# Two tile loads issued ahead of the weight loads, and router scores as column products inside the shared expert's first group

**Profiler page.** One profiled execution on the slowest core, in us unless ns is written; L12 is line 12 of the kernel. 1 busy time (PEld: TensorE's weight loads), 2 busy tenths in 40 slices (PEclk: granted clock), 3 DMA queues, 4 the chain that ended last, 5 costly groups with the idle time before them and its releaser, 6 DMA issues. The chain is left out here.

```text
span 788.3 us, 11992 instructions
## 1 busy us (share of the span) xinstructions
PE 699.5 (89%) x3832; PEld 467.1 (59%) x3833; DVE 491.9 (62%) x885; ACT 384.9 (49%) x859; POOL 328.2 (42%) x310
## 2 busy tenths in 40 slices
PE   7799999997999969999995778898898897958886
PEld 5578888886666646666664656565565573423444
DVE  1656666664411114444215778888988988996786
ACT  0466666664322113233222666766856755211965
POOL 0012211110175303322231068878878887631336
PEclk9999999997999989999999799999999998979999
DMA  9993000000021261111114202202202202000003
GB/s 257 311 426 152 0 0 0 0 1 1 2 42 22 48 197 41 40 47 47 41 40 108 96 8 88 95 1 95 95 0 95 96 0 96 0 1 0 1 2 94
DMA packets 28837, 52.91 MB, mean 67 GB/s; under 512 B 10975, under 2 KB 23683, under 8 KB 26627
## 3 DMA queue, kind: packets, MB, share of 16 engines
q1 hardware_dynamic: 20067, 47.62, 17.9%
q0 software_dynamic: 8736, 4.85, 2.5%
HBM read 42.75 MB, written 9.60 MB: 66 GB/s over the span
## 5 line engine op out<-in xcount | busy, mean ns | idle before, releaser
L495 POOL TENSOR_TENSOR arena<-arena 128x904 f32<-128x904 f32 x64 | 124.9, 1952 | 66.7 <-DVE arena L1272 59.2
L1272 DVE TENSOR_TENSOR_SCAN arena<-ps,arena 128x452 f32<-128x452 f32 x128 | 133.6, 1087 | 11.7 <-POOL arena L495 4.5
L795 ACT ACTIVATE ps<-arena,sh_w 128x448 f32<-128x448 f32 x128 | 79.2, 632 | 95.1 <-DVE arena L1272 94.7
L1575 PE MATMUL ps<-arena,work 128*128 x176 | 83.1, 596 | 0.0
L570 ACT ACTIVATE work<-ps,work 113x113 f32<-113x113 f32 x256 | 66.5, 386 | 30.6 <-DVE work L929 30.6
L1262 DVE TENSOR_TENSOR arena<-arena,ps 128x904 f32<-128x904 f32 x64 | 69.0, 1079 | 12.9 <-PE ps L1755 12.8
L434 POOL TENSOR_TENSOR xT<-work 128x452 f32<-128x452 f32 x16 | 15.1, 942 | 138.4 <-DVE work L918 138.4
L543 POOL DMA_INDIRECT answers_e<-work,slot_token x22 | 23.6, 1073 | 100.8 <-DVE work L1067 100.8
L527 POOL DMA_INDIRECT slots_in<-xn,slot x16 | 37.8, 2364 | 55.6 <-issue 55.6
L1768 PE MATMUL ps<-arena,const 128*128 128x452 f32 x80 | 40.0, 583 | 21.2 <-POOL arena L499 21.1
L1773 PE MATMUL ps<-arena,const 128*128 128x452 f32 x96 | 48.0, 628 | 10.8 <-POOL arena L495 10.8
(11 more groups left out here) (249 smaller groups left out, 1402.4 us busy)
## 6 DMA issues: line engine op xcount, KB each, us to landing
arena<-c_rows SPq DMA_DIRECT2D x8, 1808.0 KB, 6.4
arena<-in_ex_w SPq DMA_DIRECT2D x8, 1536.0 KB, 24.1
slots_in<-work SPq DMA_DIRECT2D x1, 2827.0 KB, 24.1
work<-slots_in SPq DMA_DIRECT2D x22, 128.5 KB, 2.0
xn<-answers_e SPq DMA_DIRECT2D x4, 448.0 KB
out<-resid SPq DMA_DIRECT2D x8, 224.0 KB
arena<-in_patches SPq DMA_DIRECT2D x3, 576.0 KB, 6.1
sh_w<-in_sh_w SPq DMA_DIRECT2D x1, 1536.0 KB, 12.0
```

Of the source, the lines that this page charges most:

```text
L495: pool.tensor_tensor(read[kp], state[kp], c_all[par][:, 2 * c:2 * c + 2, :].unsqueeze(2).broadcast_to([P, 2, KT, N]), ALU.mult)\
L795: act.activation(decay_ps(n)[:, :, 1:], delta[par].rearrange("p k (b s) -> p (k b) s", b=GB)[:, :, 1:], ACT.Exp, scale=a_neg[:, 2 * c + n: ...
L1272: dve.tensor_tensor_scan(state[kp][:, n].rearrange("p k s -> p (k s)"), decay_ps(n).rearrange("p q s -> p (q s)"), drive[kp][:, n].rearran ...
L1575: last = pe.matmul(ps[:, bank, :], xgT[par][:, k, :], arena[:, bass.ds(e * EW + at + k * HID, HID)], start=k == 0, stop=k == KT - 1)
```

**Timings so far.**

| What | Value |
|---|---|
| Median of three runs | 791.71 us (790.85 to 794.2) |
| Profiled execution, its own time | 790.3 us |
| Span of its trace | 788.3 us |
| Mean granted TensorE clock | 0.951 |
| TensorE matmul busy | 699.5 us (89%) |
| VectorE busy | 491.9 us (62%) |
| ScalarE busy | 384.9 us (49%) |
| GpSimd busy | 328.2 us (42%) |

**Computes.**

```python
h = h + attention(layernorm(h))
x_ = layernorm(h).reshape(16 * 113, 256)
logits = x_ @ router.T                      # 8 experts
onehot = one_hot(argmax(logits, axis=-1), 8)
# routed: only the chosen expert's answer counts
ye = (silu(x_ @ gate[e].T) * (x_ @ up[e].T)) @ down[e].T
# shared: every token
ys = silu(x_ @ w_gate_s.T) * (x_ @ w_up_s.T) @ w_down_s.T
h = h + onehot-chosen ye + ys
h = h + ssm(layernorm(h))
h = h + quantised_ffn(layernorm(h))
```

**Modification.** The loads of tiles 2 and 3 are issued behind `f_up`, ahead of the wait for the shared expert's last down product and of the weights. ScalarE's explicit table load ahead of the second layernorm's Ln is left out, and three rows of `xT2` are copied ahead of `turn_back(15)`. TensorE gets ten filler products (512 columns, bfloat16) in bank 6 ahead of the transposes; `turn2` of 4 to 7 stand ahead of the projection and 8 to 14 behind it; sixteen bank numbers replace a cycle of four. The separate scores are gone. The shared expert starts once 12 rows of `xT2` are there. In its first group stand: `turn2(15)` between gate 1 and up 1; ahead of gate 2 the scores as `pe_scores`, in which the router (padded to 32 columns) is the stationary operand and 452 tokens stream past, four groups of sequences in four column strips of the array; ScalarE's copy of them; four transposes (`pe_turn_scores`) between gate 2 and up 2; `pe_counts` between gate 3 and up 3. VectorE runs the router ahead of product 2 and the slots ahead of product 3.

```diff
-ROUTER_BANKS = (0, 1, 3, 4)
-TAIL_SEQS = 4
+ROUTER_BANKS = (0, 1, 3, 4) * 3 + (0, 1, 5, 0)
+BEFORE_BACK = 3
+TAIL_SEQS, BEFORE_PROJECT = 4, 8
+AHEAD_SEQS = 12
+ROUTED = 32
+WARM_TAIL = 10
...
-        router_w = sb("router_w", [P, KT, EXPERTS])
+        router_w = sb("router_w", [P, KT, ROUTED])
+        logitsT = e_gate[0][:, 0:4 * S]
...
                 sp.dma_start(raw_gu[:, n * FT:(n + 1) * FT, :], a[name]).then_inc(ffn_in, 16)
+            load_tile(2, 0, False)
+            load_tile(3, 1, False)
             sp.wait_ge(sdown_ps, 8)
...
-            with sp.Fori(0, (ETILES - 2) // 2) as i:
+            with sp.Fori(1, (ETILES - 2) // 2) as i:
...
-            act_rstd(act, 1, BUT_ONE_SEQS)
+            act_rstd(act, 1, BUT_ONE_SEQS, load=False)
+            for b in range(BEFORE_BACK):
+                turn_row(act, b)
             turn_back(B - 1)
...
         def act_shared(act):
+            for par in range(2):
+                gate(0, par)
+            act.wait_ge(logitsT_ps, 1)
+            act.activation(logitsT, ps[:, 7, 0:4 * S], ACT.Copy).then_inc(logitsT_ready, 1)
+            with act.Fori(1, (4 * HT) // 2) as i:
...
         def dve_router(dve):
-            dve.wait_ge(logits_ps, B)
+            dve.wait_ge(logits_ps, 1)
...
         def dve_shared(dve):
-                    if slots and m == 1:
+                    if route and m == 2:
+                        dve_router(dve)
+                    if route and m == 3:
                         dve_slots(dve)
...
+            for _ in range(WARM_TAIL):
+                pe.matmul(ps[:, 6, :], identb[:, :], identb[:, :].unsqueeze(1).broadcast_to([P, 4, P]), start=True, stop=True)
             for b in range(TAIL_SEQS):
                 pe_turn2(pe, b)
             turn_back(B - 1)
-            pe.wait_ge(moe_in, 32)
-            for b in range(TAIL_SEQS):
-                pe_score(pe, b)
+            for b in range(TAIL_SEQS, BEFORE_PROJECT):
+                pe_turn2(pe, b)
             project(B - 1)
+            for b in range(BEFORE_PROJECT, B - 1):
+                pe_turn2(pe, b)
+
+        def pe_scores(pe):
+            pe.wait_ge(xT2_ready, B)
             for k in range(KT):
+                for g in range(4):
+                    rows = slice(ROUTED * g, ROUTED * g + ROUTED)
+                    last = pe.matmul(ps[rows, 7, 0:4 * S], router_w[:, k, :], xT2[:, k, g * 4 * S:(g + 1) * 4 * S], start=k == 0,
+                                     stop=k == KT - 1, tile_position=(0, ROUTED * g), skip_group_check=True)
+            last.then_inc(logitsT_ps, 1)
+
+        def pe_turn_scores(pe):
+            pe.wait_ge(logitsT_ready, 1)
+            pe.wait_ge(resid1_ready, B)
+            for r in range(4):
+                last = pe.transpose(ps[0:S, 2, r * P:(r + 1) * P], logitsT[:, r * S:(r + 1) * S], ident)
             last.then_inc(logits_ps, 1)
...
         def pe_shared(pe):
-            pe.wait_ge(xT2_ready, B)
+            pe.wait_ge(moe_in, 32)
+            pe.wait_ge(xT2_ready, AHEAD_SEQS)
...
-                    if counts and m == 1:
-                        pe_counts(pe)
+                    if route and m == 1:
+                        pe.wait_ge(xT2_ready, B - 1)
+                    if route and m == 2:
+                        pe_scores(pe)
...
                         last.then_inc(done, 1)
+                        if route and done is sgate_ps:
+                            if m == 1:
+                                pe_turn2(pe, B - 1)
+                            if m == 2:
+                                pe_turn_scores(pe)
+                            if m == 3:
+                                pe_counts(pe)
```

More of the change, by code:

```diff
@@ L322, in build @@
         xn2_ready, xn2T_ps, xT2_ready = sem("xn2_ready"), sem("xn2T_ps"), sem("xT2_ready")
+        logitsT_ps, logitsT_ready = sem("logitsT_ps"), sem("logitsT_ready")
         logits_ps, route, chosen_ready, counts_ps, slots_ready = (sem("logits_ps"), sem("route"), sem("chosen_ready"),
@@ L613, in act_tokens, with turn_row, gate @@
                                ps[0:IMG, 4 + pair % 4, :].rearrange("p (b d) -> p b d", b=2), ACT.Copy).then_inc(img_ready, 1)
+        def turn_row(act, b):
+            act.wait_ge(xn2T_ps, b + 1)
+            act.activation(xT2[:, :, b * S:(b + 1) * S], ps[:, ROUTER_BANKS[b], 0:KT * S].rearrange("p (k s) -> p k s", k=KT), ACT.Copy).then_inc(xT2_ready, 1)
         def act_router(act):
-            for b in range(B):
+            for b in range(BEFORE_BACK, B):
                 if b == B - 1:
                     act_rstd(act, 2, ONE_SEQ, load=False)
-                act.wait_ge(xn2T_ps, b + 1)
-                act.activation(xT2[:, :, b * S:(b + 1) * S], ps[:, ROUTER_BANKS[b % 4], 0:KT * S].rearrange("p (k s) -> p k s", k=KT), ACT.Copy).then_inc(xT2_ready, 1)
+                turn_row(act, b)
         def act_shared(act):
-            with act.Fori(0, (4 * HT) // 2) as i:
-                n = 2 * i
+            def gate(n, par):
+                act.wait_ge(sgate_ps, n + par + 1)
+                act.wait_ge(sh_ready, n + par + 1)
+                act.activation(s_gate[:, par, :], ps[:, 3 + 2 * par, 0:4 * S], ACT.Silu).then_inc(sgate_ready, 1)
+            for par in range(2):
[3 more added lines that the diff above has]
+            with act.Fori(1, (4 * HT) // 2) as i:
                 for par in range(2):
-                    act.wait_ge(sgate_ps, n + par + 1)
-                    act.wait_ge(sh_ready, n + par + 1)
-                    act.activation(s_gate[:, par, :], ps[:, 3 + 2 * par, 0:4 * S], ACT.Silu).then_inc(sgate_ready, 1)
+                    gate(2 * i, par)
         def act_experts(act):
@@ L978, in dve_attention @@
             add_resid(B - 2)
+            dve.sem_inc(sh_ready, 2)
+            dve.sem_inc(sresid_ready, 2)
+            dve.sem_inc(ey_ready, 1)
             dve.wait_ge(stats_done, B + B - 1)
@@ L995, in dve_router @@
         def dve_router(dve):
-            dve.sem_inc(sh_ready, 2)
-            dve.sem_inc(sresid_ready, 2)
-            dve.sem_inc(ey_ready, 1)
-            dve.wait_ge(logits_ps, B)
+            dve.wait_ge(logits_ps, 1)
             q = Seq(dve, route)
-            q.step(dve.tensor_copy(logits, ps[0:S, 7, 0:B * EXPERTS].rearrange("p (b e) -> p b e", b=B)))
+            q.step(dve.tensor_copy(logits.rearrange("p (g r) e -> p g r e", r=4),
+                                   ps[0:S, 2, :].rearrange("p (r g e) -> p g r e", r=4, g=4)[:, :, :, 0:EXPERTS]))
             q.step(dve.tensor_reduce(rtop, logits, AX.X, ALU.max))
@@ L1041, in dve_shared, with group @@
         def dve_shared(dve):
-            def group(g, slots=False):
+            def group(g, route=False):
                 for m in range(HT):
-                    if slots and m == 1:
+                    if route and m == 2:
+                        dve_router(dve)
+                    if route and m == 3:
                         dve_slots(dve)
@@ L1053, in group @@
                     dve.tensor_tensor(r, ps[0:S, pair, :].rearrange("p (b d) -> p b d", b=2), r, ALU.add).then_inc(sresid_ready, 1)
-            group(0, slots=True)
+            group(0, route=True)
             with dve.Fori(1, 4) as g:
@@ L1332, in _ @@
             dve_clips(dve)
-            dve_router(dve)
             dve_shared(dve)
@@ L1483, in pe_attention @@
             turn_back(B - 1)
-            pe.wait_ge(moe_in, 32)
-            for b in range(TAIL_SEQS):
-                pe_score(pe, b)
+            for b in range(TAIL_SEQS, BEFORE_PROJECT):
+                pe_turn2(pe, b)
             project(B - 1)
-        def pe_score(pe, b):
-            pe.wait_ge(xT2_ready, b + 1)
+            for b in range(BEFORE_PROJECT, B - 1):
+                pe_turn2(pe, b)
+        def pe_scores(pe):
+            pe.wait_ge(xT2_ready, B)
             for k in range(KT):
-                last = pe.matmul(ps[0:S, 7, b * EXPERTS:(b + 1) * EXPERTS], xT2[:, k, b * S:(b + 1) * S], router_w[:, k, :],
-                                 start=k == 0, stop=k == KT - 1, skip_group_check=True)
+                for g in range(4):
[8 more added lines that the diff above has]
+                last = pe.transpose(ps[0:S, 2, r * P:(r + 1) * P], logitsT[:, r * S:(r + 1) * S], ident)
             last.then_inc(logits_ps, 1)
@@ L1501, in pe_turn2 @@
             for k in range(KT):
-                last = pe.transpose(ps[:, ROUTER_BANKS[b % 4], k * S:(k + 1) * S], xn2[:, b, k * P:(k + 1) * P], ident[0:S, 0:S])
+                last = pe.transpose(ps[:, ROUTER_BANKS[b], k * S:(k + 1) * S], xn2[:, b, k * P:(k + 1) * P], ident[0:S, 0:S])
             last.then_inc(xn2T_ps, 1)
[L1505 to L1512, removed]
         def pe_counts(pe):
@@ L1521, in pe_shared, with group @@
         def pe_shared(pe):
-            pe.wait_ge(xT2_ready, B)
-            def group(g, counts=False, turns=False):
+            pe.wait_ge(moe_in, 32)
+            pe.wait_ge(xT2_ready, AHEAD_SEQS)
```

(14 more changed lines are left out.)

**Predicted.** TensorE's own work was taken as the bound, the scatter chain just under it, then the wait for tile 2. 2.4 + 5.2 - 0.5 = 7.1 us off 790.3 gave 783.2, from the median 784.6; range 780.5 to 789.5.

**After the run.** The edit saved 1.2% of the run time.

| What | Before | After |
|---|---|---|
| Median, first timing | 792.06 us (790.85 to 794.2, 4 runs) | 783.44 us (778.97 to 784.51, 4 runs) |
| Ratio, 95% interval | | 0.9878 (0.9832 to 0.9923) |
| Median, second timing | 791.53 us (786.23 to 795.5, 23 runs) | 781.34 us (776.94 to 784.86, 6 runs) |
| Ratio, 95% interval | | 0.9881 (0.9838 to 0.9923) |
| Profiled execution, its own time | 790.3 us | 784.5 us |

The ratio comes with its own interval and isn't the quotient of the two medians (0.989 and 0.987); both say 1.1 to 1.3% less. Executions of one kernel differ by 1% or a little more (786.2 to 795.5 us before), so two single profiles can't be subtracted as wholes. Between the profiles before and after, 0.76 us went the wrong way before the edited part was reached.

A forecast was written before the change was run, and what follows sets the result against it.

The forecast's parts named there:

- Two gains in series: Attention tail with router, then loads of tiles 2 and 3: 2.4 + 5.2 - 0.5 = 7.1 us gained.
- the loads: Tiles 2 and 3 loaded ahead of the weights: second down product 5.2 us sooner, bounds 2.6 and 5.5.
- the tail: End of attention and router: earlier slots bring tile 0 sooner; 2.4 us left, bounds -0.3 and 5.2.
- The tail's advance: Attention's end to the router's slots: `slots_ready` at 209.3, 2.5 us sooner, bounds 0.8 and 3.3.
- first rival: Attention tail: routing comes no sooner, clock at 0.50 after the transposes or strips cost double; total 5.2, 786.5; chance 0.15.
- The scatter chain as the bound: Shared expert: tile 0 hangs on `slots_ready` by 62.2 us; TensorE arrives near 269 and stands some 4.5 us.
- The clock's price there: Wait for tile 0: the clock falls, 3.4 us of work at half speed cost 1.7 us.
- the slack: First tile transposes: TensorE came to them 1.2 to 1.9 us after the scatter chain would have allowed.
- The new wait on ScalarE: Before down(1): ScalarE's Exp waits for `a_log`, leaving TensorE a 2.6 us stall; down(1) moves from 301.61 to 296.4.
- The rival of a late `a_log`: Second down product: `a_log` late or clock falling in the stall; loads give 2.6, total about 4, 787.7; chance 0.15.
- The clock in that wait: Stall before down(1): if the clock falls, work after it loses 1.7 us; 0.5 taken.
- Strips side by side: Router scores: sixteen products, four side by side, take 1.5 us, 1.9 with start and end, against 6.0 singly.

The follow-up runs named there:

- e1: The changed kernel with the loads of tiles 2 and 3 put back behind the weights; 786.75 us, ratio 0.9933.
- e2: The kernel before with only the loads of tiles 2 and 3 moved ahead of the weights; 786.72 us, ratio 0.9935.
- e4: The changed kernel without the ten filler products ahead of the tail's transposes; 783.10 us, ratio 0.9877.
- e8: The changed kernel with ScalarE's explicit table load put back ahead of the second layernorm's Ln; one profile only, 26.55 us from mark to slots.
- e7: The changed kernel with eight repeats of a VectorE reduction ahead of `slots_ready`; 786.94 us, ratio 0.9947.
- e5: The changed kernel with twenty filler products on TensorE in the wait for tile 0; 780.90 us, ratio 0.9852.
- e3: The changed kernel with `a_log` issued first of the SSM weights, on a semaphore of its own; 778.68 us, ratio 0.9844.
- e0: The changed kernel once more, unaltered, timed beside variants against the kernel before; 781.34 us, ratio 0.9881.

**Why the prediction was right, step by step.**

- *Two gains in series* held: e1 and e2 give 4.8 us each, and their sum of 9.6 lies between the two timings of the whole. Forecast were 5.2, less 0.5, for the loads, which fits, and 2.4 for the tail, which is half of the timed 4.8; in the profiles up to gate 0 the tail measured 3.4. So the tail is the mis-sized term, and the next two points say where.
- *The tail's advance* (forecast 2.5 us to `slots_ready`) was undersized: 3.6. Undone one at a time, the fillers are 1.6 of it (e4) and the table load 0.9 (e8). The order of the transposes and the scores in strips are what is left; no run undid them. The forecast had the fillers as a cost of up to 0.7, hidden, and its first rival, that the clock falls in this stretch all the same, did not come: it stayed at 1.00. TensorE's transposes 8 to 14 took 1.79 us and not 2.2, so the shared expert began 0.7 us sooner behind the mark, and the strips took 1.65 us between neighbours (197.38 to 199.03) where 1.9 was allowed.
- *The scatter chain as the bound* held, with the 5.04 us wait (4.5 forecast); e7 shows it. The clock's price there was undersized: TensorE ran at half speed from 273.3 until about 277.7, 4.4 us and so 2.2 lost, not 1.7; e5 got 1.7 of it back. This price varies: in the seven profiles with an unfilled wait there, the work behind it ran at half speed for 3.3 us (e3) to 6.2 us (e4), 1.7 to 3.1 us lost. What made up for it in the sum is the slack, 1.9 us and not 1.6: the old transposes were taken as done at 278.3, and the earlier trace rows run to 278.67. In all gate 0 started 3.4 us sooner behind the mark (97.92 to 94.54), against 2.4 forecast and inside its bounds (whose lower end, by its own terms 0.8 + 1.2 - 2.5, is -0.5 and not -0.3).
- *The new wait on ScalarE* was the sharpest step: down(1) was put 5.2 us sooner relative to gate 0; measured from the start of gate 0 to the second down product it was 21.37 us (280.24 to 301.61) and is 16.34 (277.62 to 293.96), 5.0. The rival of a late `a_log` would have needed a landing 2.6 us later than assumed. It landed 5.8 us after its issue (285.39 to 291.19) where 5.97 had been taken from its neighbours in the queue. `f_down`, ahead of it, took 6.0 us from issue to landing in this profile, so Exp began 0.2 us after that landing.
- *The clock in that wait* (0.5 us as a mean over falling or not) varies from run to run: it fell in the first profile, in e2 and e5, and cost 1.7 (7.61 us between down products and not 5.92); it stayed in e0, e4, e7 and e8. So the forecast 7.1 lies between 6.6 and 9.3 of two profiles of the same kernel, and 1.5 and 3.1 under the timings (8.6 and 10.2). That the forecast time is only 1.2 us off the first median is in part luck: it was 3.3 off the second.
- *Strips side by side* held: sixteen products in 1.72 us, and not 6.0. The rule of the Trainium skill on the draining array (TensorEngine Tiling (Array Packing), "Key Properties") agrees with a pause of 0.66 us of weight loading ahead of the first strip (0.19 between full loads), though the products themselves show no gap there; the whole block fitted the allowance, and it changed nothing.
- The rule of the Trainium skill against me (DMA: Bandwidth & Descriptors, "Two DMAs through the same engine are not ordered") did not bite: in seven profiles with an unhidden wait `a_log` came 5.1 to 5.8 us after its issue, never later than assumed, and Exp began about 0.2 us after `f_down` had landed in each. Whether it could overtake or be overtaken in the queue no run shows.

**What to carry to other kernels.**

When a wait goes, look at the engines whose own waits it had covered, in order; here a small load queued behind a large one became the next bound, and moving it ahead of the other weights took the wait away. Where two bounds lie within 2 us of each other, speeding one engine up turns into idle time and that idle time into a lower clock, so what is saved must be counted at the second bound. Count from a mark inside the trace: executions of one kernel differ by as much as such edits are worth, and one profile can be the fastest or the slowest of its batch.

**What the runs showed of the hardware.**

- Whether the clock falls behind a wait of 2 to 3 us isn't set by its length: it fell 0.2 to 1.1 us after waits of 2.78, 2.27 and 2.14 us had ended (first profile, e5, e2), and stayed up behind 2.53, 2.17, 2.01 and 2.01 (e4, e0, e7, e8), all ahead of the same product.
- An activation table load doesn't wait for what its activation waits for: at 285.80 it ran right away and was done 4.1 us before the Exp could start.
- Sixteen products of 128 x 32 weights and 452 columns in four column strips took 1.65 us to the next product, 0.10 us each against 0.38 for one on the full array.
- GpSimd's sixteen scatters pause for 9.9 us after the eighth (from 231.13 to 241.01 in the changed kernel), and paused for 10.0 before. What ends the pause was not tried; it is the longest pause in the chain of 61 to 62 us that bounds this stage.
